# Where the fills and the weight products stand in the lead of an attention kernel

### What does this kernel compute?

```python
scores = jnp.einsum('bhqd,bhkd->bhqk', q, k)                 # 16 heads of 16
scores = jnp.where(causal, -jnp.inf, scores)
attn = jax.nn.softmax(scores / jnp.sqrt(jnp.float32(HD)), axis=-1)
ctx = jnp.einsum('bhqk,bhkd->bhqd', attn, v)
...
h = jnp.einsum('bsd,dh->bsh', x, W_exp) + b_exp              # 256 -> 1024
h = butterfly(h, up_weights, D_HIDDEN)                       # 10 stages of 2x2 pairs
h = jax.nn.gelu(h + up_bias, approximate=False)
h = butterfly(h, down_weights, D_HIDDEN)
y = jnp.einsum('bsh,hd->bsd', h, W_con) + b_con
```

### What does the change do?

Fills of the lead go to the bank of the value sums, behind the tile's peaks, wherever that bank is not in use by the matrix work; elsewhere in the lead one fill stays ahead of the peaks in the peaks' own bank. A step without matrix work gets three fills and one with it gets one, in place of two (plain tiles without matrix work) or one. `matrices(s)` itself moves behind the peaks of its step. The bank order changes so that the bank of the value sums is the last of the four, and the first products rotate through three banks in place of four.

```diff
--- before.py
+++ after.py
@@ -26,7 +26,7 @@
 POSTS = NBLK // 2
 EPS = 1e-5
 GAP_FILL = 20
-LEAD_WARM = (0,), (0, 1)
+LEAD_WARM = 1, 3
 WARM_UNTIL = 10
 
 
@@ -653,7 +653,7 @@
         up_matrix_copied = sem("b_up_matrix_copied")
         decay_step = sem("b_decay_step")
         bias_ready = sem("b_bias_ready")
-        free_banks = [p_o[:]] + [p_s[:, i] for i in range(ST.RING)]
+        free_banks = [p_s[:, i] for i in range(ST.RING)] + [p_o[:]]
         block = ctx.enter_context(nc.Block())
         N, G = ST.n, GROUPS
         SENDS = GH
@@ -950,7 +950,7 @@
                 act.activation(k.decay[:, 1], k.decay[:, 0], ACT.Exp, scale=-1.0).then_inc(decay_step, 1)
                 for t in range(HT):
                     act.wait_ge(applied, t + 1)
-                    act.activation(k.up_x[0][:, t], free_banks[t % 4][:, 0:D + 1], ACT.Copy).then_inc(up_copied, 1)
+                    act.activation(k.up_x[0][:, t], free_banks[t % 3][:, 0:D + 1], ACT.Copy).then_inc(up_copied, 1)
                 act.wait_ge(up_copied, HT)
                 for m in range(HIGH):
                     wait(act, k.high_done[0], PAIRS * m)
@@ -1122,12 +1122,12 @@
                     t = s - APPLY
                     if t == 0:
                         pe.wait_ge(k.rest_loaded, 3 * 16)
-                    wait(pe, up_copied, t - 3)
-                    pe.matmul(free_banks[t % 4][:, 0:D + 1], k.paths[:, 0, t, path_columns(LOW - 1)],
+                    wait(pe, up_copied, t - 2)
+                    pe.matmul(free_banks[t % 3][:, 0:D + 1], k.paths[:, 0, t, path_columns(LOW - 1)],
                               k.exp_cols[:, t], start=True, stop=True).then_inc(applied, 1)
                 elif 0 <= s - TURN_LOW < HT // 2:
                     for t in range(2 * (s - TURN_LOW), 2 * (s - TURN_LOW) + 2):
-                        pe.wait_ge(up_copied, 5 + t // 4)
+                        pe.wait_ge(up_copied, 7 + t // 4)
                         pe.transpose(free_banks[t // 4][:, t % 4 * P:(t % 4 + 1) * P],
                                      k.paths[:, 1, t, path_columns(LOW - 1)], k.ident[:])
                 elif 0 <= s - COMPOSE < CT:
@@ -1159,19 +1159,22 @@
                                            k.up_x[HIGH % 2][:, t, c * P:(c + 1) * P], k.ident[:])
                         if t % 4 == 3:
                             ins.then_inc(up_turned, 1)
-                elif s == 0:
-                    pe.wait_ge(up_matrix_copied, 4)
                 else:
                     return False
                 return True
 
+            def spare_bank(s):
+
+                return s < APPLY_DOWN + 3 * HT // 4 or TURN_UP <= s < TURN_UP + 3 * HT // 4
+
             def step(u, z, s, before, after):
-                made = u == 0 and matrices(s)
+                if (u, s) == (0, 0):
+                    pe.wait_ge(up_matrix_copied, 4)
                 peaks = [(v, (z + rel) % 2, j) for v, rel, j in ST.peak_due(s, u, after)]
-                if u == 0 and s < WARM_UNTIL:
+                if u == 0 and (0 <= s < WARM_UNTIL or (s < 0 and not spare_bank(s))):
                     for v, y, j in peaks:
                         wait(pe, peak_taken, N * v + j - 1)
-                        for par in range(2) if s >= 0 else LEAD_WARM[not made and ST.peaks[j][0] == "full"]:
+                        for par in range(2 if s >= 0 else 1):
                             warm(k, pe, p_m[:, j % 2 * 2 + par])
                 alone = u == UNITS - 1 and not peaks and s < N
                 if alone and s == N - ST.LEAD:
@@ -1186,6 +1189,11 @@
                     score_bank(u, z, s, 1)
                 for v, y, j in peaks:
                     peak_bank(v, y, j, 0).then_inc(peak_ready, 1)
+                if u == 0 and s < 0:
+                    made = matrices(s)
+                    if spare_bank(s):
+                        for i in range(LEAD_WARM[not made]):
+                            warm(k, pe, p_o[:])
                 if u == UNITS - 1:
                     first_block(s)
                 for v, rel, *what in ST.due("pv", s - 1, u, before, after):
```

### What did one profiled run look like?

One profiled execution on the slowest core, in us unless ns is written; L12 is line 12 of the kernel. 1 busy time (PEld: TensorE's weight loads), 2 busy tenths in 40 slices (PEclk: granted clock), 3 DMA queues, 4 the chain that ended last, 5 costly groups with the idle time before them and its releaser, 6 DMA issues. The chain is left out here.

```text
span 720.4 us, 13085 instructions; the slowest of 8 cores (712.1 to 720.4 us)
## 1 busy us (share of the span) xinstructions
PE 647.3 (90%) x4964; PEld 380.6 (53%) x4964; DVE 542.9 (75%) x735; ACT 433.9 (60%) x815; POOL 170.2 (24%) x328
## 2 busy tenths in 40 slices
PE   1789798899999999999999999879899799897987
PEld 1677343434434444344444444233588788686957
DVE  4795499988999989999998999291076787766632
ACT  2554148377788877888878888849536151633141
POOL 1450134211202222013121031270632322202020
PEclk9889799999999999999999999979899999998989
DMA  6959811192000840007400000660110000000000
GB/s 192 292 183 202 205 42 59 21 200 48 3 17 3 135 91 4 17 2 123 102 4 19 1 18 32 172 186 25 55 56 24 1 0 1 1 1 0 1 30 29
DMA packets 26214, 46.76 MB, mean 65 GB/s; under 512 B 7272, under 2 KB 13544, under 8 KB 24488
## 3 DMA queue, kind: packets, MB, share of 16 engines
q1 hardware_dynamic: 25288, 42.99, 24.6%
q10 hardware_dynamic: 864, 2.95, 1.3%
HBM read 29.54 MB, written 15.86 MB: 63 GB/s over the span
## 5 line engine op out<-in xcount | busy, mean ns | idle before, releaser
L989 ACT ACTIVATE prob<-p_score 128x512 f32<-128x512 f32 x510 | 277.1, 611 | 74.0 <-PE p_score L1013 65.5
L854 DVE TENSOR_REDUCE part_max<-p_peak 128x2 f32<-128x1024 f32 x224 | 267.5, 1216 | 27.3 <-PE p_peak L1047 25.0
L1047 PE MATMUL p_peak<-k_op,q_op 48*128 48x512 f32 (+3 forms) x640 | 195.6, 424 | 0.0
L1013 PE MATMUL p_score<-q_op,k_op 50*128 50x512 f32 (+3 forms) x601 | 189.4, 408 | 3.6 <-DVE part_max L854 1.5
L1075 PE MATMUL p_out<-prob,v_op 128*32 128x256 f32 (+3 forms) x2008 | 166.7, 410 | 0.9 <-ACT o_t L995 0.4
L1013 PEld LDWEIGHTS p_score<-q_op,k_op 50*128 50x128 f32 x601 | 87.6, 186 | 97.0 <-DVE part_max L854 49.9
L796 POOL TENSOR_SCALAR_AFFINE_SELECT prob<-prob 128x256 f32<-128x256 f32 (+1 forms) x112 | 52.0, 481 | 193.0 <-ACT prob L989 193.0
L1047 PEld LDWEIGHTS p_peak<-k_op,q_op 48*128 48x128 f32 x640 | 88.0, 187 | 14.2 <-issue 13.8
L1075 PEld LDWEIGHTS p_out<-prob,v_op 128*32 128x32 f32 x2008 | 41.3, 108 | 75.2 <-issue 39.3
L1758 PE MATMUL d_h<-x_t,up_half 128*128 128x512 f32 x288 | 74.4, 418 | 4.8 <-PEq L612 2.7
L1771 PE MATMUL d_y<-down_half,d_hidden 128*128 128x256 f32 x576 | 75.3, 292 | 3.6 <-DVE d_hidden L1497 3.6
(11 more groups left out here) (169 smaller groups left out, 677.1 us busy)
## 6 DMA issues: line engine op xcount, KB each, us to landing
q_op<-q_parts SPq DMA_DIRECT2D x18, 256.0 KB, 8.6
k_op<-k_parts SPq DMA_DIRECT2D x18, 256.0 KB, 8.6
q_parts<-a_parts SPq DMA_DIRECT2D x8, 512.0 KB, 6.4
k_parts<-a_parts SPq DMA_DIRECT2D x8, 512.0 KB, 10.0
ctx<-o_t SPq DMA_DIRECT2D x16, 256.0 KB, 2.0
x_early<-in_x SPq DMA_DIRECT2D x4, 512.0 KB, 7.8
num<-ctx SPq DMA_DIRECT2D x16, 128.0 KB
inv_rows<-inv SPq DMA_DIRECT2D x16, 128.0 KB
```

The source lines that it names most:

```text
L854: dve.tensor_reduce(part_max[:, g, 2 * p:2 * p + 2, at], tile, AX.X, ALU.max)\
L989: act.activation(prob[:, i % ST.PBUF, par, :], bank_of(u, z, s, par), ACT.Exp, scale=SCALE)\
L1013: return pe.matmul(out[:, at:at + n], k_op[z][half(par, ROWS), p, kb * P:(kb + 1) * P], q_op[z][half(par, ROWS), p, q0:q0 + n], start=True ...
L1047: return pe.matmul(bank[:, at:at + n], q_op[y][half(par, PROD), p, q0:q0 + P], k_op[y][half(par, PROD), p, key:key + n], start=start, stop ...
```

### How long did it take before?

| | |
|---|---|
| time, median of 3 (lowest to highest) | 719.83 us (719.72 to 726.57) |
| the profiled execution's own time | 723.2 us |
| its span on the slowest core | 720.4 us (712.1 to 720.4 over the cores) |
| busy on that core: PE, DVE, ACT, POOL | 647.3, 542.9, 433.9, 170.2 us |

### Did it help?

Run time went up by 2.4%.

The changed kernel takes 739.21 us (median of 4, 737.98 to 741.16), the kernel before 720.25 us (median of 4, 719.72 to 726.57). The ratio is 1.0244 with a 95% interval of 1.0167 to 1.032: the change is slower by 2.4%, where 718.8 us had been predicted. In the profiled executions the slowest core went from 720.4 to 739.4 us, and the median of the eight cores from 714.2 to 730.0 us, so the loss is on every core and not on one.

What follows compares the result with a forecast made beforehand. The prediction took VectorE to bound the lead, the only stage changed; -1.5 us of waits and +0.5 us at the start gave -1.0 us, carried unchanged to the end: 718.8 us, range 716.8 to 721.0.

Steps and rivals of the forecast that it cites:

- 5.7 us of waits to be won: In the lead, VectorE's waits for peaks after the first wait: 1.6, 3.2 and 0.9 us, 5.7 in all.
- a sum of -1.5 and +0.5 us: Over the lead: 1.5 us won from waits, 0.5 us lost at the start; -1.0 us, carried unchanged to the end.
- the waits of matrix work for ScalarE and GpSimd: In the lead, TensorE stood 1.0 us before down products, 0.9 before turns; 1.5 of 1.9 us taken back behind the peaks.
- three fills in the first steps cost 0.5 us net: First three lead steps: six more fills, 2.6 us of TensorE, against removed waits; sixth reduction about 0.5 us later.
- The way to the other side: 14 to 9 steps before lead's end, one fill: clock might halve into score steps, losing 4 to 8 us; slower 0.04.

### Why was the prediction wrong?

The prediction was 718.8 us, 1 us less than before; 739.2 us were measured.

The main cause of the loss is TensorE's clock. In four plain tiles of the lead (steps -14 to -11) the changed kernel has one fill ahead of the peaks instead of two, because its new place for fills, the bank of the value sums, is in use there. The granted clock then fell from 1.00 to 0.50 on all eight cores and came back 34 us later on seven of them, 37.5 on the last. The lead, from the first peak product to the first value product, took 81.2 us instead of 68.6 (medians of the cores), and 11.2 of these 12.6 us lie behind VectorE's sixth reduction, in the part that holds the low stretch. With two fills put back in those four tiles alone, the clock stayed full on six of eight cores, the lead took 69.0 us, and the kernel 724.7 us. With the second fill taken out of the kernel before, and nothing else, the clock fell on all eight cores. With the matrix work put back ahead of the peaks and still one fill, the clock was back within 17.1 us on seven of eight cores, and the kernel took 726.2 us. So the missing fills start the low stretch, and the new place of the matrix work makes it a long one on nearly all cores instead of a few (three of eight in the kernel before with one fill). Why the place of the same products acts on the clock is open.

Step by step:

- That VectorE bounds the lead, with 5.7 us of waits to be won: right for the kernel before. The step that failed is the one behind it, which took the clock to stay as it was and let a sum of -1.5 and +0.5 us decide. In the changed kernel the waits are 19.0 us, for a TensorE at half clock.
- That the waits of matrix work for ScalarE and GpSimd would fall behind the peaks, where VectorE has a tile in hand, for 1.5 us: wrong. In the run with two fills put back, on a core at full clock, VectorE still waited 0.91 and 0.89 us there, where it had waited 0.87 and 0.99. On all six cores at full clock the lead behind the sixth reduction took 58.6 us against 58.3 to 58.4, so a loss of 0.3 us stands where 1.5 had been forecast as gain. The reading that fits these rows is that the tile made ahead of the wait is reduced during it, as the tile before it was earlier, and the wait is met one tile later; no run isolates it.
- That three fills in the first steps cost 0.5 us net: more was lost there. From the first peak product to the sixth reduction the changed kernel took 11.7 us and the kernel before 10.2 (medians of the cores), and 2.7 us lie between the slowest cores. On the changed kernel's three cores whose half clock at the start was over within 10.2 us it was 9.7 to 10.4 us, as in the kernel before (9.3 to 10.5 on seven cores); on the five where it lasted 13.6 or 13.7 us, 11.7 to 13.2. No run isolates the six fills, so what they did to that half clock is open.
- The way to the other side was named, with its place: one fill instead of two from 14 steps before the end, the clock at half into the first score steps. It was given 4 to 8 us, 727.5 us at most (8 us more than before would be 728), and a chance of 0.04 for all that is slower. The mechanism was right; the size and the chance weren't. A low stretch of 34 us made 11.2 us of lead. The schedule could have warned of it: of the lead's 44 steps these four are the only ones that lose a fill, while the lead as a whole goes from 50 fills to 60, and they have no matrix work.
- Beyond the lead, the slowest core lost 1.3 us at the start, 1.7 in the units and 2.1 in the block passes. Behind the last value product four of its eight cores took 212 to 213 us at a granted clock of 0.77 to 0.78 (640 to 710 us), the others 206 to 207 at 0.93. When the changed kernel was run and traced again, all eight took 205 to 210 at 0.90 to 0.95. So that loss goes with a low clock in the one execution and isn't put down to the change.

The Trainium skill says in "TensorE: Matmul & The Clock Gate", Part 1, that "the default state is throttled, and activity releases the throttle". The traces agree: with four fills fewer the clock went to half though on the slowest core TensorE never stood idle for more than 0.47 us in the tiles ahead of the fall, and with fills added in the steps behind these tiles it was back after 6.8 us on six cores.

### What carries over to other kernels?

Fills that keep TensorE's clock up belong to the stretch in which they stand: when they are moved, count them tile by tile where TensorE has little else to do, and not over the stage. Read the granted clock by stretches of a few us on all cores before the busy shares, since TensorE at half clock shows as fully busy. And a wait moved behind the work of one tile gained nothing here, in a stage with two tiles of buffer that is bound by their consumer.

### What did the runs show of the hardware?

- TensorE, once at half clock, can stay there for 34.1 us with its records busy nearly all the time (5.00 of 5.00 us in most of the stretches), and come back when other products join: after 6.8 us on six cores, behind two to four added fills, when the steps behind the fall had three fills instead of one.
- The length differs between the cores of one execution of one program: 6.8, 10.2 to 10.3 and 34.1 to 34.2 us in the kernel before with one fill. The Trainium skill says in the same Part 1 that the number of slow products at a start differs between runs of one kernel; here the traces show such a spread for a fall in the middle of the work.
- Half a clock for 34 us would be 17 us if TensorE bounded the stage at either clock. The lead behind the sixth reduction lost 11.2 us, since VectorE bounds it at full clock.
